# A graph-network and mixture-of-experts kernel on one core: three tiles sent per shared chunk, a later bank wait, a feature split on GpSimd, and constant products on TensorE

## The chip, the cores and the metric

The kernel runs on one core of a Trainium2 chip. The metric is the device time of one execution in microseconds (us); lower is better. TensorE multiplies matrices into PSUM (8 banks), VectorE and ScalarE do elementwise work, GpSimd does elementwise work and issues the indirect DMAs, SyncE issues most plain DMAs. In the profile they are PE (PEld is its weight load), DVE, ACT, POOL and SP.

## The reference

The input x has 6250 rows of 256 features and 106250 edges (src, dst). Cut to what matters:

```python
def gin(h, W1, b1, gamma, beta, W2, b2):
    h = h + segment_sum(h[src], dst)
    h = relu(batchnorm(h @ W1 + b1, gamma, beta))
    return relu(h @ W2 + b2)
h = batchnorm(layernorm(x), g0, b0)
x = x + relu(gin(relu(gin(h, ...a)), ...b))
t = layernorm(x)
shared = gelu(t @ W1s + b1s) @ W2s + b2s
mask = top2_of_8(softmax(t @ Wr))            # normalised weights
routed = sum_e mask[:, e] * (gelu(t @ W1p[e] + b1p[e]) @ W2p[e] + b2p[e])
out = x + shared + routed
```

## The kernel before

The rows are 50 tiles of 125, and two tiles are a chunk (25 chunks). Products in the network part and the router are plain float32; the aggregation and the feed-forward networks split each float32 operand into a high and a low part and add three products.

The stages in order of time: layer norm, turning to features on partitions (`turn`), statistics; first product `first_product` with W1a, with the edge keys made beside it; the aggregation of layer 0, where TensorE sums 30 dense tiles with counted adjacency blocks (`apply`), 20 tiles with gathered rows (`add_slot`, gathers by GpSimd at line 758), and builds the counts (`build_pair`, line 1170); batch norm, `inner_product` and `next_product`; the aggregation of layer 1; batch norm, `last_product` (line 1303), turn and `router`; the routing chain on VectorE (lines 1803 to 1855), which gives each row two positions in a list sorted by expert; the shared network; the experts over blocks of 256 sorted rows.

Every engine runs its own instruction list in order, and semaphores join them. In the shared network, chunk c goes like this. TensorE (`shared(c)`) waits for the features of the chunk, split in parts, and, by `wait_count(pe, ffn_taken, c - 1)`, for the output bank of chunk c - 2 to be read. It makes 48 products into four hidden banks (line 1348), ScalarE makes the gelu and its high part (lines 1064 and 1058), VectorE the low part (`shared_gelu_low`, line 1889), and TensorE the second product in four quarters, each behind its low part, into one of two output banks (line 1363). VectorE adds the bank into TMP and then into X (`add_shared`, lines 1862 and 1865), which counts `ffn_taken` and lets SyncE store the rows.

For the first two chunks GpSimd splits the features (`first_parts`, lines 782 and 784) and makes the low gelu parts (`first_gelu`, line 790), since VectorE is busy with the routing chain. For all others VectorE does both (`feat_parts`, lines 1881 and 1883). Behind the routing chain VectorE does the features of chunk 2, the first four sends and the additions of chunks 0 and 1, then enters its loop over chunks.

A send (`send(i, q)`, lines 1895 to 1898) copies a normalised row tile with its weights and positions into a buffer, after a wait until the scatters that read this buffer before have landed (`scattered[q]`). Three buffers lie in STAGE and the last one in the second half of TMP. In chunks 2 to 13 one send stands behind each low gelu part. GpSimd issues two indirect scatters for each tile (`scatter`, line 808) into `slots` in HBM. When all have landed it loads the first block of slots, which the last shared chunk turns (`turn_slots(0)`), and splits the weights of the first expert (`split_parts`, lines 768 and 770). SyncE loads these weights when the positions are there.

`IOTAL` and `IOTAK` are float16 constants of 128x256 and 128x500 elements, made at the start for the building of the counts.

## Time and profile before

| what | value |
|---|---|
| median of 3 runs | 2307.51 us (2305.26 to 2310.33) |
| the profiled execution | 2308.71 us |
| its span | 2307.0 us |
| TensorE busy | 2165.7 us, 94% |
| VectorE, ScalarE, GpSimd busy | 56%, 53%, 50% |
| mean granted TensorE clock | 0.985 |

The profile is one execution, and its times are counted from the start of the span. An engine's busy time leaves out waits. A TensorE instruction's end is modelled and overlaps the next one's start. The granted clock is a share of full speed, 2.4 GHz; 0.50 is the lower level, 1.2 GHz.

### The profile page before, as it was taken

Reading aid. Unit: us, or ns where it says so; the run is one execution under the profiler, and the core shown is the slowest. Engines: PE = TensorE matmul, PEld = TensorE weight load, DVE = VectorE, ACT = ScalarE, POOL = GpSimd, SP = SyncE. Lnnn points to the kernel's source line nnn. Section 1 sums busy time; section 2 is a strip of 40 time slices with the busy share of each in tenths; the row PEclk is TensorE's granted clock in tenths of the full one; section 3 lists DMA queues with packets and bytes.
Section 4 is the critical chain, followed back from the end, with each engine's and each line's share of the span. In section 5 each row is a group of like instructions: output and inputs, shape, how many; then the busy total and the mean of one; then the engine's idle time right before and its main releaser. Section 6 shows DMA issues by size and latency. Waiting matters only on the chain. (4 is left out here: it accounts for less than half of the span.)

```text
span 2307.0 us, 38557 instructions
## 1 busy us (share of the span) xinstructions
PE 2165.7 (94%) x12788; PEld 1818.0 (79%) x12789; DVE 1285.7 (56%) x3141; ACT 1229.4 (53%) x2176; POOL 1152.6 (50%) x1037
## 2 busy tenths in 40 slices
PE   3799999999989999999998889999999999999997
PEld 2566666666668777777776779999999999999996
DVE  8687777777744333333334875564455555555554
ACT  5676666666634444444443754555544554455443
POOL 4537777777740377777772227871023232233222
PEclk9999999999999999999998999999999999999998
DMA  6478888888875688888887604330223333233222
GB/s 147 140 236 265 264 260 268 268 264 263 260 260 199 216 279 270 277 279 273 276 278 211 151 23 126 104 88 22 72 52 83 78 80 81 46 78 81 46 44 37
DMA packets 188529, 388.88 MB, mean 169 GB/s; under 512 B 31024, under 2 KB 114786, under 8 KB 187531
## 3 DMA queue, kind: packets, MB, share of 16 engines
q0 software_dynamic: 86560, 219.08, 34.4%
q1 hardware_dynamic: 75507, 137.24, 18.9%
q10 hardware_dynamic: 26359, 31.26, 4.1%
q8 instruction: 55, 0.90, 0.2%
q14 instruction: 48, 0.39, 0.1%
HBM read 275.98 MB, written 111.41 MB: 168 GB/s over the span
## 5 line engine op out<-in xcount | busy, mean ns | idle before, releaser
L758 POOL DMA_INDIRECT gathered_parts<-table,gnn x720 | 727.1, 1010 | 413.5 <-issue 182.2
L1234 PE MATMUL PS<-parts,counts 125*125 125x512 f32 x3000 | 903.9, 407 | 6.8 <-ACT counts L965 6.8
L1234 PEld LDWEIGHTS PS<-parts,counts 125*125 125x125 f32 x3000 | 544.4, 187 | 118.3 <-issue 5.1
L1683 DVE TENSOR_SCALAR slot_hot<-gnn 128x125 fp32r<-128x125 f32 x720 | 217.4, 304 | 385.8 <-PE PS L1247 384.2
L835 POOL DMA_INDIRECT out<-H,TOKEN x104 | 189.5, 1822 | 444.7 <-DVE TOKEN L1953 414.9
L1086 ACT ACTIVATE FT<-PS,B 128x256 f32<-128x256 f32 x416 | 174.4, 473 | 300.8 <-PE PS L1403 292.4
L929 ACT CAST staged_counts<-PS 128x500 uint8<-128x500 f32 (+1 forms) x390 | 241.1, 624 | 162.0 <-PE PS L1170 158.2
L1417 PE MATMUL PS<-weight,slot_gelu_parts 128*128 128x512 f32 x832 | 298.1, 400 | 12.9 <-DVE slot_gelu_parts L1933 12.9
L1403 PE MATMUL PS<-slot_feat_parts,weight 128*128 128x256 f32 x2496 | 307.6, 282 | 0.0
L1403 PEld LDWEIGHTS PS<-slot_feat_parts,weight 128*128 128x128 f32 x2496 | 302.7, 189 | 2.3
L1247 PE MATMUL PS<-gathered_parts,slot_hot 128*125 128x512 f32 x720 | 294.7, 409 | 8.7 <-DMA gathered_parts<-table,gnn 8.5
L965 ACT CAST counts<-staged_counts 125x1250 fp32r<-125x1250 uint8 x165 | 203.5, 1236 | 108.3 <-PE PS L1234 102.0
L1419 PE MATMUL PS<-weight,slot_gelu_parts 128*128 128x256 f32 x832 | 232.8, 280 | 0.0
L1933 DVE TENSOR_TENSOR slot_gelu_parts<-FT,slot_gelu_parts 128x512 fp32r<-128x512 f32 x208 | 137.9, 690 | 153.1 <-ACT slot_gelu_parts L1079 153.1
L1417 PEld LDWEIGHTS PS<-weight,slot_gelu_parts 128*128 128x128 f32 x832 | 156.0, 188 | 49.4 <-DVE slot_gelu_parts L1933 14.8
L1247 PEld LDWEIGHTS PS<-gathered_parts,slot_hot 128*125 128x125 f32 x720 | 133.8, 186 | 42.2 <-DMA gathered_parts<-table,gnn 16.7
L1348 PE MATMUL PS<-shared_feat_parts,shared_weight 128*128 128x250 f32 x1200 | 149.5, 285 | 17.0 <-DVE shared_feat_parts L1883 11.9
L1348 PEld LDWEIGHTS PS<-shared_feat_parts,shared_weight 128*128 128x128 f32 x1200 | 145.5, 193 | 19.9 <-DVE shared_feat_parts L1883 14.4
L1064 ACT ACTIVATE H<-PS,B 128x250 f32<-128x250 f32 x200 | 83.0, 468 | 140.9 <-PE PS L1348 137.1
L1419 PEld LDWEIGHTS PS<-weight,slot_gelu_parts 128*128 128x128 f32 x832 | 156.9, 189 | 0.0
L1170 PE MATMUL PS<-window_hot,low_hot 128*128 128x250 f16 x750 | 153.5, 283 | 2.5 <-DVE window_hot L1615 2.1
L1363 PE MATMUL PS<-shared_weight,shared_gelu_parts 128*125 128x256 f32 x1200 | 146.7, 281 | 1.8 <-POOL shared_gelu_parts L790 1.2
(241 smaller groups left out, 2714.8 us busy)
## 6 DMA issues: line engine op xcount, KB each, us to landing
kept_counts<-staged_counts SPq DMA_DIRECT2D x30, 781.2 KB, 5.3
table<-parts SPq DMA_DIRECT2D x50, 448.0 KB
slots<-gnn ACTq DMA_DIRECT2D x54, 265.0 KB, 5.2
H<-slots SPq DMA_DIRECT2D x51, 265.0 KB, 2.7
z<-gnn SPq DMA_DIRECT2D x100, 125.0 KB, 4.0
restaged_counts<-kept_counts SPq DMA_DIRECT2D x15, 781.2 KB, 6.7
staged_counts<-kept_counts SPq DMA_DIRECT2D x15, 781.2 KB, 6.8
gathered_parts<-table,gnn POOLq DMA_INDIRECT x720, 4.3
```

The source lines that it names most:

```text
L758: nc.gpsimd.indirect_dma_start(out=GATHERED[:, q % RING, s % PER, :].bitcast(F32), out_offset=None, in_=tables[layer], in_offset=bass.Indi ...
L835: nc.gpsimd.indirect_dma_start(out=out, out_offset=bass.IndirectOffsetOnAxis(ap=TOKEN[:, h:h + 1], axis=0), in_=SLOTOUT[:, h, :], in_offse ...
L929: nc.scalar.copy(STAGED[tile % 2][:, :, 2 * WIN * p:2 * WIN * p + wide * WIN].rearrange("q h (w d) -> q h w d", d=WIN), count_psum[pair % ...
L965: nc.scalar.copy(A32[0:NODE, BH * b:BH * b + BH, :], staged_counts(layer, tile)[0:NODE, BH * b:BH * b + BH, :]).then_inc(laid_act, 1)
L1086: nc.scalar.activation(GELU_ALL[:, f, :], slot_hidden_psum[f], ACT.Gelu, bias=B1[:, ds(e + 1, 1), f]).then_inc(slot_gelu, 1)
L1234: t = nc.tensor.matmul(sum_psum[0][i % 2], A32[0:NODE, h, :], H2[0:NODE, h, :], start=h == 0, stop=h == TILES - 1)
L1247: nc.tensor.matmul(sum_psum[1][j % 2], HOT[:, n % HOTS, 0:NODE], GATHERED[:, q % RING, s % PER, :], start=k == 0, stop=False).then_inc(slo ...
L1348: t = nc.tensor.matmul(hidden_psum[f], W1S[wp][:, k, f * 128:(f + 1) * 128], SHARED_FEAT[:, xp, k, :], start=k == 0 and n == 0, stop=k == ...
L1403: t = nc.tensor.matmul(slot_hidden_psum[f], W1X[q][wp][:, k, f * 128:(f + 1) * 128], SLOTFEAT[:, xp, k, :], start=k == 0 and n == 0, stop= ...
L1417: nc.tensor.matmul(slot_ffn_psum[:, h, :, :], high, W2XX[q][:, :, f, :], start=f == 0, stop=False)
L1419: t = nc.tensor.matmul(slot_ffn_psum[:, h, 1, :], low, W2X[q][0][:, f, :], start=False, stop=f == NF - 1)
L1683: v.tensor_scalar(HOT[:, n % HOTS, 0:NODE], IOTAN, DREL[:, s:s + 1], None, ALU.is_equal)\
```

## The change

It sends three tiles in each shared chunk instead of four. It makes the features of chunk 2 on GpSimd, lets TensorE wait for the output bank only ahead of the second product, and moves the addition of chunk 1 into VectorE's chunk 2. And it has TensorE issue products of the two constants, 500 columns each, whose results nobody reads: 20 ahead of the first product, 18 ahead of the aggregation of layer 0, 24 behind the aggregation of each layer.

```diff
--- before.py
+++ after.py
@@ -375,7 +375,7 @@
         DOWN = MISC[0:NODE, 40:48]
         assert 7 * TE + 4 * TILES <= WORDS // 2
         S0, S1, S2, S3 = [cut(E_, 7 * TE + i * TILES, [TILES])[0:NODE] for i in range(4)]
-        SEND = 4
+        SEND = 3
         POS32 = sb("POS32", [NODE, SEND, TOPK], I32)
         META = sb("META", [128, 2 * HB, 1 + EXPERTS])
         TOKEN = sb("TOKEN", [128, HB], I32)
@@ -794,8 +794,7 @@
             for c in range(2):
                 for j in range(NF // 2):
                     first_gelu(c, j)
-                if c == 0:
-                    first_parts(1)
+                first_parts(c + 1)
 
 
 
@@ -1181,6 +1180,13 @@
                                              W1A[:, k, :], start=k == 0, stop=k == KD - 1)
                 t.then_inc(h0_made, 1)
 
+            def keep_warm(bank, count):
+
+                for _ in range(count):
+                    nc.tensor.matmul(PS[:, bank, 0:2 * KEYS], IOTAL[:, :, 0], IOTAK[:, :, :].rearrange("p k o -> p (k o)"),
+                                     start=True, stop=True)
+
+            keep_warm(6, 20)
             pe.wait_ge(feat0, CHUNKS)
             pe.wait_ge(gnnw_in, 16)
             for c in range(CHUNKS):
@@ -1220,6 +1226,8 @@
                     pe.wait_ge(any_done, GROUPS * TILES * (layer + 1) + 1)
 
                 pe.sem_inc(applied, 1)
+                if layer == 0:
+                    keep_warm(7, 18)
 
                 def apply(i, h, layer=layer, rows_ready=rows_ready):
                     n = DENSE * layer + i
@@ -1275,6 +1283,7 @@
                         turn_sum(0)
                     for n in range(slot_tiles(g - 6), slot_tiles(g - 5)):
                         turn_sum(1)
+                keep_warm(7, 24)
 
 
                 def inner_product(c, p):
@@ -1337,11 +1346,10 @@
 
             def shared(c):
                 first = isinstance(c, int) and c < 2
-                if first:
+                if isinstance(c, int) and c < 3:
                     pe.wait_ge(first_feat, c + 1)
                 else:
-                    pe.wait_ge(shared_feat, c - 1)
-                wait_count(pe, ffn_taken, c - 1)
+                    pe.wait_ge(shared_feat, c - 2)
                 for f in range(NF):
                     for k in range(KD):
                         for n, (wp, xp) in enumerate(terms):
@@ -1352,6 +1360,7 @@
                         t.then_inc(hidden, 1)
                 if last(c):
                     turn_slots(0)
+                wait_count(pe, ffn_taken, c - 1)
                 for j in range(NF // 2):
                     if first:
                         pe.wait_ge(first_low, NF // 2 * c + j + 1)
@@ -1374,6 +1383,7 @@
             nc.tensor.matmul(PS[0:NODE, 6, 0:TE], TRI[:, :], mask, start=True, stop=True)
             nc.tensor.matmul(PS[:, 7, 0:TE], ONES[0:NODE, :], mask, start=True, stop=True).then_inc(counted, 1)
             shared(1)
+            shared(2)
 
 
             def turn_slots(s):
@@ -1387,7 +1397,7 @@
                                                 SLOTROW[:, h, k * 128:(k + 1) * 128], IDENT[:, :])
                 t.then_inc(slot_turned, 1)
 
-            with pe.Fori(2, CHUNKS - 1) as c:
+            with pe.Fori(3, CHUNKS - 1) as c:
                 shared(c)
             shared(CHUNKS - 1)
 
@@ -1879,7 +1889,7 @@
             def feat_parts(c):
                 dve.wait_ge(hidden, NF // 2 * c)
                 v.tensor_copy(SHARED_FEAT[:, 0, :, :], feat_chunk(c)).then_inc(feat_high, 1)
-                dve.wait_ge(feat_high, c - 1)
+                dve.wait_ge(feat_high, c - 2)
                 v.tensor_tensor(SHARED_FEAT[:, 1, :, :], feat_chunk(c),
                                 SHARED_FEAT[:, 0, :, :].bitcast(F32), ALU.subtract).then_inc(shared_feat, 1)
 
@@ -1909,17 +1919,18 @@
                     keep_meta(0)
                 else:
                     feat_parts(c + 1)
+                if isinstance(c, int) and c == 2:
+                    add_shared(1)
                 add_shared(c)
 
-            feat_parts(2)
             for q in range(SEND):
                 send(0, q)
             dve.wait_ge(send_ready, 3 * SEND)
             add_shared(0)
-            add_shared(1)
 
             sends = TILES // SEND
-            with dve.Fori(2, sends + 1) as c:
+            shared_chunk(2, SEND)
+            with dve.Fori(3, sends + 1) as c:
                 shared_chunk(c, SEND)
             shared_chunk(sends + 1, TILES % SEND)
             with dve.Fori(sends + 2, CHUNKS - 1) as c:
```

## Rows read from the trace of the kernel before

**Rows 1.** Waits, TensorE from 1400, VectorE from 1383 to 1537 us: us, times, longest.
```profile
PE PS L1348 <- DVE shared_feat_parts L1883: 11.7, 10, 3.3
...
DVE TMP L1895 <- DMA slots<-TMP,POS: 13.8, 10, 3.0
```

**Rows 2.** Windows: length, engines' busy us (instructions), clock, DMA share, GB/s.
```profile
1400.17:1413.12 12.95, 12.95 (x97) 12.95 (x97) 6.95 (x20) 6.61 (x13) 9.64 (x9) 0.87 0.36 98
1413.12:1536.59 123.47, 115.14 (x962) 113.32 (x961) 73.44 (x194) 66.09 (x130) 99.38 (x80) 1.00 0.40 106
1571.79:1650.93 79.14, 79.14 (x674) 79.14 (x673) 35.20 (x56) 46.27 (x91) 0.00 (x0) 1.00 0.08 23
```

**Rows 3.** TensorE timeline: start, length, engine, line, what; [idle before, its releaser].
```profile
1372.24 5.92 PE L1363 MATMUL PS<-shared_weight,shared_gelu_parts 128*125 128x256 f32 x48
1383.16 7.41 PE L1348 MATMUL PS<-shared_feat_parts,shared_weight 128*128 128x250 f32 x48 [5.00 <-DVE TMP L1862]
...
1400.17 7.45 PE L1348 MATMUL PS<-shared_feat_parts,shared_weight 128*128 128x250 f32 x48 [3.33 <-DVE shared_feat_parts L1883]
...
1413.12 5.81 PE L1348 MATMUL PS<-shared_feat_parts,shared_weight 128*128 128x250 f32 x48
```

**Rows 4.** TensorE timeline, at and behind the four gaps.
```profile
73.84 17.35 PE L1180 MATMUL PS<-gnn 128*125 128x256 f32 x64 [5.32 <-ACT gnn L892]
...
138.29 0.76 PE L1234 MATMUL PS<-parts,counts 125*125 125x512 f32 x1 [4.88 <-ACT counts L965]
...
149.21 1.17 PE L1234 MATMUL PS<-parts,counts 125*125 125x512 f32 x4
...
150.38 1.17 PE L1234 MATMUL PS<-parts,counts 125*125 125x512 f32 x4
...
687.60 6.66 PE L1285 MATMUL PS<-gnn 128*128 128x250 f32 x16 [6.46 <-ACT gnn L1011]
...
1250.90 10.14 PE L1303 MATMUL PS<-gnn 128*125 128x256 f32 x32 [6.46 <-ACT gnn L1011]
```

**Rows 5.** Windows: the stretches behind three of the gaps.
```profile
1250.90:1257.00 6.10, 6.10 (x15) 4.77 (x16) 1.38 (x2) 1.92 (x4) 0.00 (x0) 0.50 1.08 312
...
687.60:693.70 6.10, 6.10 (x15) 4.96 (x16) 0.87 (x2) 1.92 (x4) 0.00 (x0) 0.50 1.01 431
138.30:144.20 5.90, 5.90 (x21) 3.55 (x21) 4.57 (x16) 5.46 (x8) 2.88 (x2) 0.50 0.56 206
```

**Rows 6.** GpSimd's scatters, line 808: durations, idle time ahead of them, landing.
```profile
L808 POOL DMA_INDIRECT slots<-STAGE,POS x76: 1173/1182/1686, 1382.0 to 1538.0; - x76
...
  issue: 22.0, 72
...
DMA to landing us min/median/max: 3.6/4.0/6.4
```

**Rows 7.** VectorE timeline, 1370 to 1399 us.
```profile
1370.82 0.17 DVE L1843 TENSOR_SCALAR MISC<-MISC 125x8 f32<-125x8 f32 x1
1371.02 1.19 DVE L1844 TENSOR_SCALAR MISC<-MISC 125x8 f32<-125x8 f32 x1
...
1379.73 0.68 DVE L1883 TENSOR_TENSOR shared_feat_parts<-FT,shared_feat_parts 128x500 fp32r<-128x500 f32 x1
...
1390.32 0.65 DVE L1895 TENSOR_SCALAR STAGE<-X,MV,LN 125x256 f32 x1 [0.49 <-DMA slots<-STAGE,POS]
...
1398.05 0.41 DVE L1895 TENSOR_SCALAR TMP<-X,MV,LN 125x256 f32 x1 [2.99 <-DMA slots<-TMP,POS]
```

**Rows 8.** GpSimd timeline, 1361 to 1382 us.
```profile
1361.64 0.95 POOL L782 CAST shared_feat_parts<-FT 128x500 fp32r<-128x500 f32 x1
1362.67 1.25 POOL L784 TENSOR_TENSOR shared_feat_parts<-FT,shared_feat_parts 128x500 fp32r<-128x500 f32 x1
1370.92 5.28 POOL L790 TENSOR_TENSOR shared_gelu_parts<-H,shared_gelu_parts 128x500 fp32r<-128x500 f32 x4 [7.00 <-ACT shared_gelu_parts L1058]
1381.95 1.30 POOL L808 DMA_INDIRECT slots<-STAGE,POS  x1 [5.75 <-DVE POS L1898]
```

## The prediction

> **What bounds the kernel now.** I read the page first: TensorE is busy 94% of the span, so time can come only from stretches where TensorE stands or runs slowly. The change touches two kinds of them. I looked for the first kind in the waits of the shared network's stage, 1350 to 1662 us. From 1400 us to 1537 us TensorE stood 11.7 us in ten waits for VectorE's split of the next chunk's features, and VectorE stood 13.8 us in ten waits for the scatter that reads TMP, the fourth tile's send buffer [rows 1]. The busy time by stretch gives the price: seven chunks without sends take 79.14 us, 11.31 us each, with TensorE never idle; the ten chunks 4 to 13, nearly all with four sends, take 123.47 us, 12.35 each [rows 2]. Chunks 2 and 3 are worse: 1400.17 - 1383.16 = 17.01 us, and 12.95 us. The timeline of TensorE says why [rows 3]: chunk 1 ends at 1378.16 us, chunk 2 starts at 1383.16 behind a wait of 5.00 us for VectorE's first addition into TMP, and chunk 3 at 1400.17 behind 3.33 us. In chunk 3 the first product takes 7.45 us against 5.81 in chunk 4, since the clock is granted at 0.87 over that chunk [rows 2, 3].
>
> The second kind is slow TensorE after an idle gap. Behind the gaps of 4.88, 6.46 and 6.46 us before the sum of layer 0, the inner products and the last products [rows 4] the granted clock is 0.50, that is 1.2 of 2.4 GHz, for 5.9 to 6.1 us [rows 5]. By 6.1 us at half speed, 3.0 us are lost behind a gap, if no other engine sets the pace there.
>
> **The change, part by part.** 1. *Three sends a chunk.* GpSimd issues two scatters a tile, 1.18 us each with 0.31 us between them (22.0 us in 72 pauses) [rows 6]: eight take 11.9 us and a few longer ones of up to 1.69 make it the 12.35. Six cost 9.0 to 9.7 us, below TensorE's 11.31, so chunks 4 to 13 fall to the pace of the undisturbed ones: 123.47 - 10 x 11.31 = 10.4 us. Their number grows: sends now go to chunk 17 instead of 13. I cost the four extra chunks at nothing, since GpSimd's last scatter moves only from 1538.0 [rows 6] to some 1570 us; its load of the first slots and the weight split (20 us) then end near 1595, and the last shared chunk, which needs them, runs at 1635. If that cover were gone, every us of lateness would be paid. What is late next is the landing of the third tile. From issue to landing a scatter takes 4.0 us, at most 6.4 [rows 6]. The sixth issue starts some 9.4 us behind the first send, so it has landed at 13.4 us; its buffer is wanted at 11.3 + 2.8 = 14.1 us. That leaves 0.7 us, and about 0.5 more before TensorE itself would wait for the features.
>
> 2. *Bank wait moved, third chunk's features on GpSimd.* VectorE's two split instructions (the second 0.68 us, together 1.1 [rows 7]) leave its routing chain, the first addition no longer gates chunk 2, and the second addition goes from ahead of the loop to behind the features of chunk 3, where the second product of chunk 3 wants it 6 us later: nothing. GpSimd does the split instead, behind its last gelu part, 1370.92 + 5.28 = 1376.2 us, for 0.95 + 1.25 us as in its like for chunk 1 [rows 8]: ready at 1378.4, where chunk 1's products end. So chunk 2 starts at about 1378.5, 4.7 us earlier. Against this stands GpSimd's split running beside VectorE's routing chain: there an 8-element TENSOR_SCALAR took 1.19 us beside a GpSimd pass where its like took 0.17 [rows 7]. I take 1.1 us of delay for two GpSimd passes (bounds 0 and 2.2), which eats the 1.1 us saved, so the positions, the first send and the first scatter (1381.95 [rows 8]) stay where they are. The Trainium skill, page "Advanced Engine Details and Errata", section "VectorE Performance Modes", says that VectorE's second SBUF port is shared with GpSimd and that the two block each other there. By that rule taken in full for both passes the sum would be 1.1 us less; the row agrees.
>
> With scatters where they are, the second product of chunk 2 (from 1384.2) now meets the landings: VectorE got the first buffer back at 1390.32 [rows 7] and cannot make the second gelu part before 1391. So most of the 4.7 us gained goes into a new wait of TensorE *inside* chunk 2, some 5.5 us behind the first quarter of the product. Not lost is the fourth tile: VectorE stood 2.99 us for it, to 1398.05 [rows 7]; without it the features of chunk 3 are made at 1396.5 and chunk 3 starts at about 1396.8, 3.4 us earlier. The slow clock (1.6 us) stays, since the idle time only moves. Parts 1 and 2 together: 3.4 + 10.4 = 13.8 us. Bounds: 12.5 (landings of 6.4 us in a few chunks) and 18.5 (the first landing comes 4 us behind its issue, so that chunk 2 hardly stalls and the clock stays up).
>
> 3. *Constant products.* No row has this shape. Four 512-column and two 250-column products, 2548 columns, take 150.38 - 149.21 = 1.17 us at full clock [rows 4], so 500 columns cost 0.23 us and 0.46 at half. The page "TensorE: Matmul & The Clock Gate" of the Trainium skill (Part 1) has N/2.4 GHz plus 2.5 ns, 0.21 us for 500; by it each set would be a tenth shorter, and no set would end later. 18, 20 and 24 of them take 4.1, 4.6 and 5.5 us, ahead of gaps of 4.88, 5.32 and 6.46 us [rows 4]: they fit, at full clock.
> - Before layer 0's sum, 18: the slow 5.9 us go, 3.0 at most. But ScalarE is busy 5.46 of these 5.90 us [rows 5] with counts that the built pairs wait for, so I take 1.0 (bounds 0 and 3.0).
> - Behind layer 0, 24: TensorE works without a stop after the gap while VectorE has 0.87 and ScalarE 1.92 of 6.10 us [rows 5]: the full 3.0 us (2.0 to 3.1).
> - Behind layer 1, 24: 3.0 are there, but the DMA share is 1.08 in the same stretch [rows 5], with the x and z pieces the next chunks need. I take 1.5 (0 to 3.5).
> - At the start, 20: here the clock reads 1.00, yet 64 products take 17.35 us [rows 4] where 16 at half clock take 6.66; 64 at full would take 13.3. TensorE is slow for the first 6 us. So the constant products start slow too: 13 at 0.46, the rest at 0.23, some 7.6 us into a gap of 5.32. They end 2.3 us late, and the first product then runs fast at once, which is worth 3.0: 0.7 us net (bounds -3.9, if they stay slow to the end and warm nothing, and 2).
>
> All of it moves the work behind it forward, since TensorE has no other long gap up to each next stage. Sum: 13.8 + 1.0 + 3.0 + 1.5 + 0.7 = 20.0 us. The profiled execution took 2308.7 us (span 2307.0): 2288.7. The median of the runs shown is 1.2 us below that execution: 2287.5.
>
> **The rivals.** *Third tile late:* if landings take about 5.7 us in the send chunks instead of 4.0, the 1.2 us of slack is used up and TensorE waits 0.5 us in each of 14 chunks, 7 us: 2294.5. For it: 6.4 us occurs. Against: the median is 4.0 with more scatters a chunk than after. Chance 0.08. *Constant products do not hold the clock:* part 3 gives nothing, and the set at the start costs up to 3.9 us: 2308.7 - 13.8 + 3.9 - 1.2 = 2297.6. For it: no row shows such products, and at the start the recorded clock does not show the slow stretch at all. Against: behind all three later gaps the clock came back while TensorE worked on [rows 4, 5]. Chance 0.10. *Everything flows:* the first landing is early, and the gains before the sum and behind layer 1 come in full: 5 + 2 + 1.5 more, 2279. Chance 0.14. *Slower:* the landing becomes the loop's limit. A wait for the third tile sets chunks 4 to 17; above a period of 11.31 + 20/14 = 12.7 us the whole gain is gone. That takes landings beyond 4.0 + 1.2 + 1.4 = 6.6 us each time, above the largest seen; at 7.5 us the time would be 2307.5 + 14 x 0.9 = 2320. Chance 0.05.
>
> **How the numbers follow.** Forecast 0.63, the rivals 0.08, 0.10, 0.14 and 0.05. Time 2287.5, the likeliest case. The range 2279 to 2298 reaches to the second and third rival and leaves out the slower one and the tails. A difference of 0.2%, 4.6 us, is about what a measurement can tell from none. Faster by more 0.91, within it 0.04, slower 0.05.
>
> **What would show it.** Right: TensorE's starts of chunks 14 to 17 lie 11.3 us apart; VectorE's wait for TMP is gone but perhaps in chunk 2; chunk 2 starts near 1378.5 less the shift of the earlier stages; in chunk 2 the second product is broken by some 5.5 us; the granted clock is 1.00 behind the layer sums; the stage behind layer 0 begins at the same distance from it and runs 3 us shorter. Wrong: a wait for the third send buffer in most chunks; 0.50 behind the constant products; the first product starting over 3 us later than 73.8 us; the last shared chunk waiting for the first slots.

## The result and the profile after

The changed kernel takes 2287.86 us (median of 4 runs, 2286.86 to 2290.63) against 2308.92 us of the kernel before (median of 4, 2305.26 to 2310.34) beside it. The ratio is 0.9917, with an interval of 0.9905 to 0.993: faster by 0.8%, clear of the noise. The forecast was 2287.5 us. The profiled execution took 2286.86 us. The same kernel was run again later, as e12, beside the kernel before (2306.27 us): 2289.94 us, ratio 0.9924 (0.9909 to 0.994).

The head of the page of the changed kernel:

```profile
span 2285.1 us, 38723 instructions
...
PE 2167.6 (95%) x12874; PEld 1814.0 (79%) x12875; DVE 1284.0 (56%) x3139; ACT 1228.1 (54%) x2176; POOL 1139.0 (50%) x1039
```

TensorE is busy 2167.6 us (before 2165.7), though it has 86 more products to make. These take 19.5 us (the timeline below), so everything else keeps it busy 17.6 us less. The starts in TensorE's timeline split the 21.9 us between the two spans:

| stretch | before | after | difference | predicted |
|---|---|---|---|---|
| start to first product | 73.8 | 74.9 | +1.1 | +2.3 |
| first product to sum of layer 0 | 64.5 | 59.9 | -4.6 | -3.0 |
| sum of layer 0 to first inner product | 549.3 | 548.2 | -1.0 | -1.0 |
| first inner product to sum of layer 1 | 90.6 | 87.6 | -3.0 | -3.0 |
| sum of layer 1 to first product of `last_product` | 472.7 | 473.5 | +0.8 | 0 |
| first product of `last_product` to chunk 0 | 99.1 | 94.7 | -4.4 | -1.5 |
| chunk 0 to chunk 4 | 63.1 | 59.8 | -3.3 | -3.4 |
| chunk 4 to first expert product | 249.6 | 239.3 | -10.3 | -10.4 |
| first expert product to end | 644.3 | 647.2 | +2.9 | 0 |

The waits of the changed kernel, TensorE from 1335 and VectorE from 1372, both to 1560 us (us, times, longest), against [rows 1]:

```profile
PE PS L1372 <- DVE shared_gelu_parts L1899: 6.5, 1, 6.5
...
PE PS L1356 <- POOL shared_feat_parts L784: 0.5, 1, 0.5
...
DVE STAGE L1905 <- DMA slots<-STAGE,POS: 7.1, 1, 7.1
...
DVE TMP L1905 <- DMA slots<-TMP,POS: 0.7, 1, 0.7
```

The ten waits for the features and the ten for TMP are gone. One long wait for a landing is left, 7.1 us of VectorE, and one of 6.5 us of TensorE behind it. TensorE's timeline of the changed kernel, chunks 2 to 4, against [rows 3]:

```profile
1367.47 5.86 PE L1356 MATMUL PS<-shared_feat_parts,shared_weight 128*128 128x250 f32 x48 [0.52 <-POOL shared_feat_parts L784]
1373.17 1.59 PE L1372 MATMUL PS<-shared_weight,shared_gelu_parts 128*125 128x256 f32 x12
1381.25 6.21 PE L1372 MATMUL PS<-shared_weight,shared_gelu_parts 128*125 128x256 f32 x36 [6.49 <-DVE shared_gelu_parts L1899]
1387.29 5.81 PE L1356 MATMUL PS<-shared_feat_parts,shared_weight 128*128 128x250 f32 x48
...
1398.60 5.81 PE L1356 MATMUL PS<-shared_feat_parts,shared_weight 128*128 128x250 f32 x48
```

Chunk 2 starts right behind chunk 1, 12.5 us behind chunk 1's start instead of 17.0, and then its second product breaks behind the first quarter for 6.49 us. So chunk 3 comes 19.8 us behind chunk 2, where it came 17.0 behind. The timelines of VectorE and of GpSimd in the changed kernel show what holds it, against [rows 6 to 8]:

```profile
1365.45 2.40 DVE L1863 TENSOR_TENSOR edge_arena<-edge_arena 125x400 f32<-125x400 f32 x2
...
1380.05 0.41 DVE L1905 TENSOR_SCALAR STAGE<-X,MV,LN 125x256 f32<-125x256 f32 x1 [7.12 <-DMA slots<-STAGE,POS]
```

```profile
1364.93 0.95 POOL L782 CAST shared_feat_parts<-FT 128x500 fp32r<-128x500 f32 x1
1365.96 1.46 POOL L784 TENSOR_TENSOR shared_feat_parts<-FT,shared_feat_parts 128x500 fp32r<-128x500 f32 x1
1371.02 1.24 POOL L807 DMA_INDIRECT slots<-STAGE,POS  x1 [3.61 <-DVE POS L1908]
```

The landing over all scatters of the changed kernel:

```profile
DMA to landing us min/median/max: 3.6/4.1/7.5
```

The first scatter starts at 1371.02 us and the first buffer is free at 1380.05, 9.0 us later; before it was 1381.95 and 1390.32, 8.4 us. Counted from the start of chunk 1, the first scatter comes 0.3 us later than before (16.0 us against 15.7) and the free buffer 1.0 us later (25.1 against 24.1). In the windows of the changed kernel (length, busy us of each engine, granted clock, DMA share, GB/s), against [rows 2, 5]:

```profile
110.00:113.50 3.50, 3.33 (x16) 2.26 (x15) 3.41 (x7) 3.19 (x7) 0.00 (x0) 1.00 0.48 146
134.75:140.60 5.85, 4.69 (x26) 2.59 (x27) 5.07 (x18) 5.85 (x10) 2.13 (x2) 1.00 0.55 202
683.02:689.10 6.08, 6.08 (x29) 5.42 (x30) 1.80 (x5) 2.62 (x6) 0.00 (x0) 1.00 1.03 438
1244.07:1250.20 6.13, 5.26 (x23) 4.29 (x24) 3.32 (x6) 2.89 (x6) 0.00 (x0) 1.00 1.15 323
...
1256.00:1262.00 6.00, 5.64 (x13) 4.46 (x14) 3.12 (x9) 2.37 (x5) 0.00 (x0) 0.50 1.26 249
1367.47:1387.29 19.82, 13.33 (x96) 13.12 (x97) 10.90 (x33) 6.60 (x13) 12.21 (x10) 0.83 0.57 178
1381.25:1387.29 6.04, 6.04 (x36) 6.04 (x37) 4.53 (x12) 0.00 (x0) 4.82 (x4) 0.69 0.28 73
1387.29:1398.60 11.31, 11.31 (x98) 11.31 (x97) 6.85 (x17) 6.61 (x13) 6.72 (x6) 1.00 0.40 109
1398.60:1511.67 113.07, 113.07 (x963) 113.07 (x961) 66.15 (x170) 66.10 (x130) 75.63 (x61) 1.00 0.35 94
```

Chunks 4 to 13 (the last row) take 113.07 us, 11.31 each, with TensorE never idle. Chunk 3 takes 11.31 us at a clock of 1.00, where it took 12.95 at 0.87. The slow stretch now lies in chunk 2: behind the wait of 6.49 us, 36 products take 6.04 us at a clock of 0.69, where 48 take 5.8 at full clock. The clock behind the three later gaps is 1.00 instead of 0.50, though it falls to 0.50 once more from 1256 us. TensorE's timeline at the gaps, against [rows 4]:

```profile
69.38 5.12 PE L1186 MATMUL PS<-IOTAK,iota_low 128*128 128x500 f16 x20
74.90 18.27 PE L1179 MATMUL PS<-gnn 128*125 128x256 f32 x80 [0.40 <-ACT gnn L891]
...
129.71 3.96 PE L1186 MATMUL PS<-IOTAK,iota_low 128*128 128x500 f16 x18
134.75 0.46 PE L1242 MATMUL PS<-parts,counts 125*125 125x512 f32 x1 [1.08 <-ACT counts L964]
...
676.39 5.23 PE L1186 MATMUL PS<-IOTAK,iota_low 128*128 128x500 f16 x24
683.02 3.62 PE L1294 MATMUL PS<-gnn 128*128 128x250 f32 x16 [1.41 <-ACT gnn L1010]
...
1237.44 5.22 PE L1186 MATMUL PS<-IOTAK,iota_low 128*128 128x500 f16 x24
1244.07 3.69 PE L1312 MATMUL PS<-gnn 128*125 128x256 f32 x16 [1.40 <-ACT gnn L1010]
...
1256.36 6.55 PE L1312 MATMUL PS<-gnn 128*125 128x256 f32 x16 [4.01 <-ACT gnn L1010]
```

Every set ends ahead of its gap's end. The products behind are faster from the first one on: 16 in 3.62 us instead of 6.66 behind layer 0, and 80 in 18.27 us at the start, 0.23 each, where 64 took 17.35, 0.27 each.

### The profile page after: what moved, and what is told of

Read it like the earlier page. It is cut to its first block and busy times, and to the rows that moved or that the text cites. A ratio compares the mean times of both kernels' runs of the same rounds, so it can differ in the third digit from the quotient of the medians.

```text
span 2285.1 us, 38723 instructions
## 1 busy us (share of the span) xinstructions
PE 2167.6 (95%) x12874; PEld 1814.0 (79%) x12875; DVE 1284.0 (56%) x3139; ACT 1228.1 (54%) x2176; POOL 1139.0 (50%) x1039
## 5 line engine op out<-in xcount | busy, mean ns | idle before, releaser
L1693 DVE TENSOR_SCALAR slot_hot<-gnn 128x125 fp32r<-128x125 f32 x720 | 222.5, 311 | 382.2 <-PE PS L1255 380.6
L834 POOL DMA_INDIRECT out<-H,TOKEN x104 | 172.7, 1660 | 464.7 <-DVE TOKEN L1964 439.6
L1255 PE MATMUL PS<-gathered_parts,slot_hot 128*125 128x512 f32 x720 | 295.1, 410 | 10.4 <-DMA gathered_parts<-table,gnn 10.4
L1372 PEld LDWEIGHTS PS<-shared_weight,shared_gelu_parts 128*125 128x125 f32 x1200 | 145.0, 187 | 9.0 <-DVE shared_gelu_parts L1899 6.7
```

Source lines behind the costliest of these rows:

```text
L834: nc.gpsimd.indirect_dma_start(out=out, out_offset=bass.IndirectOffsetOnAxis(ap=TOKEN[:, h:h + 1], axis=0), in_=SLOTOUT[:, h, :], in_offse ...
L1255: nc.tensor.matmul(sum_psum[1][j % 2], HOT[:, n % HOTS, 0:NODE], GATHERED[:, q % RING, s % PER, :], start=k == 0, stop=False).then_inc(slo ...
L1372: t = nc.tensor.matmul(ffn_psum[:, ds(c % 2, 1), i, :], SHARED_GELU[:, xp, f, i * NODE:(i + 1) * NODE], W2S[wp][:, f:f + 1, :], start=i == ...
L1693: v.tensor_scalar(HOT[:, n % HOTS, 0:NODE], IOTAN, DREL[:, s:s + 1], None, ALU.is_equal)\
```

## The experiments

All stages of all runs, from the starts in TensorE's timeline of each profile, in us. The columns: front, first product to sum of layer 0; mid, first inner product to sum of layer 1; late, first product of `last_product` to chunk 0; chunks 1 to 4; 4 to 14; 0 to 24; experts, first expert product to the end; the span; and the ratio of the times to the kernel before on the same chip. The ratios rest on 4 to 10 executions of each changed kernel and 4 to 16 of the kernel before. "Before" and "after" are the two profiles read above.

| run | front | mid | late | 1-4 | 4-14 | 0-24 | experts | span | ratio (95%) |
|---|---|---|---|---|---|---|---|---|---|
| before | 64.5 | 90.6 | 99.1 | 46.9 | 123.5 | 300.9 | 644.3 | 2307.0 | 1 |
| after | 59.9 | 87.6 | 94.7 | 43.6 | 113.1 | 287.3 | 647.2 | 2285.1 | 0.9917 (0.9905 to 0.993) |
| e1 | 60.4 | 87.6 | 95.7 | 45.5 | 124.9 | 301.6 | 647.4 | 2301.9 | 0.9978 (0.9967 to 0.9989) |
| e2 | 63.6 | 90.2 | 97.0 | 43.9 | 113.1 | 287.7 | 645.8 | 2292.9 | 0.9935 (0.9911 to 0.9958) |
| e3 | 59.9 | 87.6 | 95.3 | 46.5 | 124.1 | 301.8 | 643.7 | 2294.5 | 0.9963 (0.9948 to 0.9978) |
| e4 | 59.7 | 87.6 | 95.7 | 43.5 | 113.0 | 287.1 | 647.0 | 2285.6 | 0.991 (0.989 to 0.993) |
| e5 | 64.8 | 87.5 | 97.7 | 43.7 | 113.1 | 287.5 | 646.0 | 2291.7 | 0.9936 (0.9917 to 0.9956) |
| e6 | 60.3 | 87.5 | 95.2 | 44.2 | 113.0 | 287.8 | 643.9 | 2283.2 | 0.9911 (0.9889 to 0.9933) |
| e7 | 59.9 | 87.6 | 94.5 | 42.1 | 117.3 | 290.1 | 644.9 | 2284.5 | 0.9931 (0.9909 to 0.9953) |
| e8 | 61.9 | 87.6 | 97.4 | 43.7 | 113.1 | 287.4 | 642.1 | 2284.9 | 0.9902 (0.988 to 0.9924) |
| e9 | 59.9 | 87.5 | 98.9 | 42.7 | 113.1 | 286.5 | 647.9 | 2288.2 | 0.9909 (0.9896 to 0.9923) |
| e10 | 63.0 | 90.5 | 98.4 | 42.4 | 113.0 | 286.1 | 643.9 | 2290.9 | 0.9928 (0.9913 to 0.9942) |
| e11 | 59.9 | 87.6 | 97.4 | 43.3 | 113.0 | 287.0 | 641.8 | 2282.1 | 0.989 (0.9875 to 0.9905) |
| e12 | 59.8 | 87.6 | 95.0 | 44.1 | 113.3 | 287.9 | 647.4 | 2287.0 | 0.9924 (0.9909 to 0.994) |

**e1: four sends again.** The changed kernel with one line back as it was.

```diff
-        SEND = 3
+        SEND = 4
```

> The changed kernel with four sends a chunk again; all else as changed. My theory (GpSimd's eight scatters set the pace of the send chunks): the ten or so chunks that send four tiles fall back to about 12.35 us each, VectorE waits for TMP in most of them, and the time is 9 to 11 us above the changed kernel, near 2298. Rival (the early chunks were late because of the bank wait, and once it is moved the pace comes back by itself): chunks stay at 11.3 us and the time is within 3 us of the changed kernel. Second rival (more sends a chunk end the sends earlier and free VectorE): no slower at all.

Measured: 2302.12 us. Chunks 4 to 13 take 124.9 us, and the waits of the kernel before are back (TensorE, then VectorE, from 1380 to 1560 us):

```profile
PE PS L1356 <- DVE shared_feat_parts L1893: 10.9, 11, 1.6
...
DVE TMP L1905 <- DMA slots<-TMP,POS: 14.3, 11, 2.0
```

By the ratios that is some 14 us above the changed kernel, more than the 9 to 11 expected: chunks 4 to 13 take 11.9 us longer, chunks 1 to 3 another 1.8, and the first chunks behind the sends 0.5. The first rival, that the pace comes back by itself, falls.

All the rest of the change, constants included, is worth 0.0022 of the time with four sends (4.1 us in the medians). The shared network takes 301.6 us, as before.

**e2: no constant products.** The changed kernel without the three calls of `keep_warm`.

```diff
-            keep_warm(6, 20)
...
-                if layer == 0:
-                    keep_warm(7, 18)
...
-                keep_warm(7, 24)
```

> The changed kernel without any of the constant products. By the prediction they are worth 6.2 us (0.7 + 1.0 + 3.0 + 1.5). By the milestones of the two traces they are worth 11.2 us up to the start of the shared network (1350.0 against 1338.8). The first says 2294, the second 2299. In the trace the second says: the aggregation of layer 0 starts near 138.3 us, not 134.8, and the last products behind layer 1 start at half clock.

Measured: 2293.79 us. This is what the prediction's price gives (2294), not the 2299 of the milestones. Its shared network keeps the gain (287.7); front and mid fall back by 3.7 and 2.6 us.

**e3: constant products only.** The kernel before with `keep_warm` and its three calls.

```diff
+            keep_warm(6, 20)
...
+                if layer == 0:
+                    keep_warm(7, 18)
...
+                keep_warm(7, 24)
```

> The kernel before with the constant products alone. If the two kinds of gain are independent, this one and the changed kernel without constants add up to the whole 19 to 21 us: the shared network starts at 1339, and the time is 10 to 12 us below before, near 2297. A rival in which an earlier start only meets a later wait (the same chunk pace set by GpSimd) gives the same here, since nothing in the shared network waits for anything from before it but the first weights; if they were late, the gain would be below 8.

Measured: 2297.97 us against 2306.24, 8.3 us less, where 10 to 12 were expected; the interval reaches 3.5 us to either side. Front and mid are those of the changed kernel to 0.1 us, the shared network takes 301.8. So by stages the two halves of the change are separate: e2 holds one, e3 the other.

**e4: the third chunk's features on VectorE.** The changed kernel with the features of chunk 2 made as before, but the bank wait still moved.

```diff
-                first_parts(c + 1)
+                if c == 0:
+                    first_parts(1)
...
+            feat_parts(2)
             for q in range(SEND):
```

> The changed kernel with the features of chunk 2 split on VectorE again, behind the routing chain and ahead of the first sends; three sends and the moved bank wait stay. If the chunk 2 stretch is bound by the landing of the first scatter, then chunk 2 starts 3 to 4 us later but its product meets landings only about 1 us later, so that chunk 3 starts 0 to 2 us later: the time is within 2 us of the changed kernel. If an early chunk 2 is worth what its start shows (4.5 us), the time is 4 to 5 us above.

Measured: 2286.5 us. Chunk 2 starts at 14.3 us behind chunk 1 instead of 12.5, chunk 3 comes 17.9 us behind it instead of 19.8, and chunks 1 to 4 take 43.5 against 43.6 us. Where the split is done makes no difference: what is gained ahead of chunk 2 is waited for inside it. The first scatter lies 15.7 us behind the start of chunk 1, as before, against 16.0 with the split on GpSimd.

**e5: no set ahead of the first product.**

```diff
-            keep_warm(6, 20)
```

> The changed kernel without the first 20 constant products, ahead of the first product. The prediction gave them 0.7 us. The traces give 4.6 us: in the kernel before, the aggregation began 64.45 us after the first product, in the changed one 59.85, and the slow clock was gone both from 73.8 to 79.8 us and from 110 to 113 us. If the second is theirs, the aggregation starts 3 to 4 us later here, with a clock of 0.5 somewhere near 110 us, and the time is 3 to 4 us above the changed kernel. If the dip near 110 us was only chance, it is 1 to 2 us.

Measured: 2291.02 us, and its front takes 64.8 us, 4.9 more than after. The windows of e5 show where:

```profile
74.50:80.00 5.50, 5.50 (x16) 4.49 (x17) 0.69 (x1) 2.36 (x5) 5.17 (x5) 1.00 0.00 0
110.00:113.50 3.50, 3.50 (x13) 2.79 (x13) 0.17 (x1) 1.59 (x3) 0.00 (x0) 0.59 0.38 118
```

The same two in the changed kernel (the second stands above):

```profile
74.90:80.40 5.50, 5.50 (x25) 4.47 (x26) 1.84 (x4) 3.96 (x8) 5.25 (x4) 1.00 0.22 63
```

Without the set TensorE makes 16 instructions in 5.5 us instead of 25, at a recorded clock of 1.00 in both, and 36 us later it meets a stretch at 0.59 with 13 instead of 16 in 3.5 us. The kernel before has 0.51 there, behind a gap of 2.13 us:

```profile
108.80 0.40 PE L1170 MATMUL PS<-window_hot,low_hot 128*128 128x250 f16 x2 [2.13 <-DVE window_hot L1615]
...
110.00:113.50 3.50, 3.50 (x13) 2.78 (x12) 1.82 (x4) 1.84 (x7) 0.00 (x0) 0.51 0.18 59
```

The set does not decide this fall alone. All profiles have the gap of 2.1 us near 108 us. Behind it the clock falls in three of the four without the set (before, e2, e5) and in one of the ten with it, e8. The windows of e10, without the set, and of e8, with it:

```profile
110.00:113.50 3.50, 3.50 (x20) 2.83 (x18) 2.17 (x4) 2.93 (x9) 0.00 (x0) 1.00 0.25 82
```

```profile
106.00:110.00 4.00, 3.33 (x10) 2.66 (x10) 0.62 (x2) 1.59 (x3) 0.00 (x0) 0.57 0.50 155
```

The front tells the two effects apart: 63.0 us in e10, with the slow start alone, and 61.9 in e8, with the fall alone, against 59.8 with neither (e12). So the set at the start is worth some 3.2 us of the front, and the fall costs some 2.0 us where it comes.

**e6: no set behind layer 1.**

```diff
-                keep_warm(7, 24)
+                if layer == 0:
+                    keep_warm(7, 24)
```

> The changed kernel without the 24 constant products behind layer 1. Prediction: they are worth 1.5 us, since the z and x pieces come at the pace of the DMA. The traces say 4.4 us from the end of layer 1 to the shared network. If the pieces set the pace (VectorE waited 2.57 us and ScalarE 2.59 us for them in the changed kernel), these waits vanish here as TensorE comes later and the loss is 1 to 2.5 us; if the slow clock also comes back behind the later gaps, it is 3.5 to 4.5 us.

Measured: 2285.29 us, no slower than the change. The late stage takes 95.2 us without the set, and 94.5 to 98.9 us in the ten profiles that have it (97.0, 98.4 and 99.1 in e2, e10 and before, which have no set). So the 4.4 us that the first pair of profiles shows in this stage can't be put down to the set. The set does work on the spot: in the first 10 us of the stage the mean granted clock is 1.00 in all ten profiles with it and 0.70 to 0.80 in the four without. What moves the stage comes later: over the whole of it the clock is 0.95 or 0.96 in the six profiles with the set that take 94.5 to 95.7 us, and 0.91 to 0.93 in the four that take 97.3 to 98.9 (e5, e8, e9, e11). In e6 it is 0.93.

**e7: the first expert's weights later.** SyncE holds back the 2 MB load that starts with the first positions, until nine tiles are sent. SyncE stores the output behind this load on the same list, so the stores of the first chunks are held back with it.

```diff
             sp.wait_ge(filled, 16 * HB * DENSE)
+            sp.wait_ge(send_ready, 9 * SEND)
             load_expert(sp, 0, 0, expert_in[0])
```

> The changed kernel with SyncE's load of the first expert's weights (2 MB) held back until the first nine tiles are sent, behind chunk 2. My theory: this load shares the DMA engines with the first scatters and makes the first land 7.5 us behind its issue instead of 4; without it VectorE gets its buffer back 2.5 to 4 us earlier, the 6.49 us wait of TensorE in chunk 2 shrinks to 3 or 4 us, and the time is 2.5 to 4 us below the changed kernel. Rival: the first scatter is slow for a reason of its own (first use of that queue behind a pause), and nothing moves.

Measured: 2289.79 us, ratio 0.9931, so not the 2.5 to 4 us below the changed kernel that were expected. VectorE's first wait for a landing is 3.92 instead of 7.12 us, with two more behind it:

```profile
1375.86 0.41 DVE L1906 TENSOR_SCALAR STAGE<-X,MV,LN 125x256 f32<-125x256 f32 x1 [3.92 <-DMA slots<-STAGE,POS]
...
1378.72 0.41 DVE L1906 TENSOR_SCALAR STAGE<-X,MV,LN 125x256 f32<-125x256 f32 x1 [1.67 <-DMA slots<-STAGE,POS]
...
1382.11 0.41 DVE L1906 TENSOR_SCALAR TMP<-X,MV,LN 125x256 f32<-125x256 f32 x1 [2.25 <-DMA slots<-TMP,POS]
```

From 1368 to 1392 us the landing takes 4.0 us, at most 4.5, against 4.6 and at most 7.5 in the changed kernel. So traffic on SyncE's list does stretch the landings. Two things are gone from there: the 2 MB load, issued at 1369.3 us in the changed kernel, and the output stores of 250 KB each that follow from 1372.6 us. The run does not tell which does how much. But chunk 3 comes only 1.5 us earlier (18.4 us behind chunk 2 instead of 19.8), and chunks 4 to 13 pay 4.2 us when the load and four stores come (landings then take up to 7.9 us). TensorE's timeline of e7 shows it in chunk 4:

```profile
1408.78 2.92 PE L1373 MATMUL PS<-shared_weight,shared_gelu_parts 128*125 128x256 f32 x12 [2.49 <-DVE shared_gelu_parts L1900]
```

**e8: the second bias earlier.** GpSimd loads it when the last hidden bank is made, not when the shared network is finished.

```diff
-            pool.wait_ge(ffn_done, CHUNKS)
+            pool.wait_ge(hidden, NF // 2 * CHUNKS)
             pool.dma_start(B2X, b2p.partition_broadcast(128)).then_inc(b2_in, 16)
```

> The changed kernel with the 1 MB load of the experts' second biases issued when the last hidden product of the shared network is made, instead of behind its last output product. The first expert block waits for that load: 4.08 us of idle TensorE in the changed kernel and 2.32 before, with the clock at half behind the longer one. The load comes 5.8 us earlier here; theory: the wait is gone, and the time is 3.5 to 5.5 us below the changed kernel. Rival: the wait is really for the gelu chain of the first block, and at most 1 us goes.

Measured: 2283.82 us, and the experts take 642.1 us instead of 647.2: the wait is gone, the stage gives the 3.5 to 5.5 us expected, and the rival falls. The interval of its ratio (0.988 to 0.9924) overlaps those of the changed kernel, so the whole time alone would not show it. The first expert products behind the load, in TensorE's timeline, first in the kernel before:

```profile
1671.35 0.50 PE L1417 MATMUL PS<-weight,slot_gelu_parts 128*128 128x512 f32 x1 [2.32 <-DVE slot_gelu_parts L1933]
```

in the changed kernel:

```profile
1648.32 0.79 PE L1427 MATMUL PS<-weight,slot_gelu_parts 128*128 128x512 f32 x1 [4.08 <-DVE slot_gelu_parts L1944]
```

and in e8:

```profile
1648.94 0.48 PE L1427 MATMUL PS<-weight,slot_gelu_parts 128*128 128x512 f32 x1
```

The windows of the 6 us from these products on, first of the kernel before, then of the changed one:

```profile
1671.35:1677.35 6.00, 6.00 (x35) 5.28 (x36) 3.12 (x6) 2.29 (x2) 0.00 (x0) 1.00 0.67 221
```

```profile
1648.32:1654.32 6.00, 6.00 (x27) 5.21 (x28) 3.12 (x6) 2.66 (x2) 0.00 (x0) 0.76 0.39 123
```

This is where the +2.9 us in the last row of the first table lies. The issue rows give the 1 MB load of the bias 5.7 us to landing before and 7.5 us after, so TensorE's wait grew from 2.32 to 4.08 us; and behind the longer wait the clock is 0.76 and 27 instructions are done instead of 35. All fourteen profiles fall into the same three groups. No wait (e8, e11): 641.8 and 642.1 us. A wait of 1.87 to 2.63 us with the clock at 1.00 behind it (before, e3, e6, e7, e10): 643.7 to 644.9. A clock of 0.72 to 0.76 behind it, with waits of 2.34 and 2.54 us (e2, e5) or of 3.59 to 4.08 (after, e1, e4, e9, e12): 645.8 to 647.9.

**e9: chunk 2 sends behind its features.** In chunk 2 alone, the three sends stand behind the low gelu parts and the features of chunk 3.

```diff
                     feat_parts(c + 1)
+                if behind:
+                    for j in range(tiles):
+                        send(c - 1, j)
+                    dve.wait_ge(send_ready, 3 * (SEND * (c - 1) + tiles))
...
-            shared_chunk(2, SEND)
+            shared_chunk(2, SEND, behind=True)
```

> The changed kernel with the three sends of chunk 2 put behind the chunk's gelu parts and the split of the next features, instead of between them; the other chunks stay. Theory: the 6.5 us wait of TensorE in chunk 2 is VectorE standing for the landing of the first scatter with the gelu parts queued behind it. With the sends last in the chunk, the step from chunk 2 to chunk 3 falls from 19.9 us to 11.3 or 11.5; the sends and two additions are then late for the low parts of chunk 3, which gives back 2 to 4 us there. Net 4 to 6 us below the changed kernel. Rival: the landings are late enough that chunk 3 pays it all back, and the start of chunk 4 stays where it was, 43.6 us behind chunk 1's start.

Measured: 2285.64 us; on the same chip the changed kernel (e12) took 2289.94, with ratios of 0.9909 and 0.9924 whose intervals overlap. Chunk 2 now runs through in 11.4 us, and chunk 3 takes 18.9. TensorE's timeline of e9:

```profile
1382.16 5.81 PE L1356 MATMUL PS<-shared_feat_parts,shared_weight 128*128 128x250 f32 x48
1391.44 4.75 PE L1372 MATMUL PS<-shared_weight,shared_gelu_parts 128*125 128x256 f32 x24 [3.47 <-DVE shared_gelu_parts L1899]
1397.61 1.68 PE L1372 MATMUL PS<-shared_weight,shared_gelu_parts 128*125 128x256 f32 x12 [1.42 <-DVE shared_gelu_parts L1899]
```

Chunks 1 to 4 take 42.7 us against 43.6 and 44.1 in the two profiles of the changed kernel: about 1 us of the wait's 6.5, and not the 4 to 6 expected. So nearly the rival's case holds: chunk 3 pays back all but 1 us, and the rest of the 4.3 us between the two medians can't be put down to the edit. This order moves the wait and does not remove it: the first landing is late here too.

**e10: three sends alone.** The kernel before with three sends, and with the addition of chunk 1 in VectorE's chunk 2. It has to go there, since that addition overwrites TMP's half, which holds the third tile now being sent.

```diff
-        SEND = 4
+        SEND = 3
...
+                if isinstance(c, int) and c == 2:
+                    add_shared(1)
                 add_shared(c)
...
-            add_shared(1)
...
-            with dve.Fori(2, sends + 1) as c:
+            shared_chunk(2, SEND)
+            with dve.Fori(3, sends + 1) as c:
```

> The kernel before with three sends a chunk alone. The addition of chunk 1 moves into chunk 2 with it, since tile 3 is now sent there and must be sent before its rows are added to; the bank wait and the features of chunk 2 stay as before, and there are no constant products. From the runs so far the earlier start of chunk 2 is worth nothing: with four sends in the changed kernel the shared network took 301.6 us from first to last chunk, as in the kernel before (300.9), and the features on VectorE again cost nothing (287.1 against 287.3). So I expect 287 to 289 us here, and 11 to 14 us below before. If the moved bank wait is worth the 3 us that remain of chunk 2's late start, it is 290 to 292.

Measured: 2290.78 us against 2306.27, ratio 0.9928: 15.5 us less, more than the 11 to 14 expected. The shared network takes 286.1 us, below the expected 287 to 289; the 290 to 292 of a bank wait worth its 3 us falls. The bank wait is where it was, 4.5 us where it was 5.0 (TensorE's waits of e10, 1365 to 1560 us, whole):

```profile
PE PS L1348 <- DVE TMP L1862: 4.5, 1, 4.5
PE PS L1363 <- DVE shared_gelu_parts L1889: 0.5, 1, 0.5
```

Yet chunks 1 to 4 take 42.4 us, less than the 43.6 to 44.1 in the six profiles with three sends, the moved wait and the split (after, e2, e5, e6, e8, e12): TensorE waits 4.5 us ahead of chunk 2, and then no wait breaks the chunk, which takes 13.6 us with a slow clock at its start (its first product takes 7.38 us).

**e11: e8 and e9 together.**

```diff
-            pool.wait_ge(ffn_done, CHUNKS)
+            pool.wait_ge(hidden, NF // 2 * CHUNKS)
...
-            shared_chunk(2, SEND)
+            shared_chunk(2, SEND, behind=True)
```

> The changed kernel with the sends of chunk 2 behind the features and the early load of the second biases, together. The two waits lie in different stages, so the gains should add: 4 to 6 and 2 to 5 us, 6 to 10 us below the changed kernel run beside it.

Measured: 2281.28 us (2278.69 to 2284.36), ratio 0.989 (0.9875 to 0.9905); the changed kernel beside it 2289.94. Its experts take 641.8 us, as in e8; its chunks 1 to 4 take 43.3. It is the fastest of all here. It lies 8.7 us below the changed kernel in the medians on one chip, in the expected 6 to 10 but more than the 5.6 us of the expert stage and the 0.8 of chunks 1 to 4; the late stage, 97.4 against 95.0, stands on the other side.

**e12: the changed kernel again**, with no edit, to see how far its stages move by themselves.

> The changed kernel once more, on the same chip as the three others, to see how far its stages move between profiles. The shared network from first to last chunk should again take 287.3 us within 0.5; the stage from the last products of layer 1 to the shared network took 94.5 to 97.7 us in seven profiles with the same instructions, so I expect it anywhere in that span; the time 18 to 21 us below before.

Measured: 2289.94 us, 16.3 us below before, less than the 18 to 21 expected. Front, mid, late, 0-24 and experts are within 0.6 us of the first profile; 0-24, at 287.9, is just outside the 0.5 us expected. The late stage is the one that does not keep still over the runs: e8, e9 and e11, with the same instructions up to there, have 97.4, 98.9 and 97.4.

## Why the prediction held, point by point

**Three sends, chunks 4 to 13: right.** The step said 123.47 - 10 x 11.31 = 10.4 us; it measured 10.4. In the kernel before, GpSimd never stood for more than 0.3 us between its scatters from 1413 to 1536 us; the larger part of its waits there, whole:

```profile
POOL slots L808 <- issue: 17.1, 56, 0.3
```

So issuing set the pace. e10 shows that the number of sends alone does it and e1 that nothing else does. The third tile's landing was never late in these chunks: VectorE has no wait for TMP or STAGE behind chunk 2. The rival *Third tile late* and the *Slower* one fall with that. The sends to chunk 17, costed at nothing, cost nothing: from chunk 14 to the first expert product it took 126.1 us before and 126.2 after.

**Up to chunk 3: the sum right, two steps wrong.** The forecast had chunk 2 start 4.7 us earlier (4.5 measured), a broken second product with 5.5 us of wait (6.49) and chunk 3 3.4 us earlier; it came 1.7 us earlier by the distance from chunk 1 (32.3 us instead of 34.0). The step that failed is "With scatters where they are": it took over the free first buffer of the kernel before, 24.1 us behind the start of chunk 1. It came at 25.1. Of this 1.0 us, 0.3 are a later first scatter and 0.7 a longer landing. e7 shows where part of the landing's length comes from: SyncE's 2 MB load, which starts with the positions, and the stores behind it stretched landings to 7.5 us, where they take at most 4.5 without them. I had the 6.4 us as a bound and did not ask what flows beside the first scatters. The other failed step is "The slow clock (1.6 us) stays, since the idle time only moves": it moved with the idle time. The 36 products behind the wait in chunk 2 ran at 0.69, so chunk 3 started 7.2 us behind the free buffer, where 6.5 were forecast, and chunk 3 itself ran at 1.00 in 11.31 us, 1.6 less than before. That 3.3 us stand where 3.4 were forecast is luck: 1.7 us lost to these two things met 1.6 us given back.

**The moved bank wait and GpSimd's split: worth nothing.** The forecast's 3.4 us up to chunk 3 came from the dropped fourth tile alone, and the runs show as much: with three sends the other two edits add nothing. e4 without the split is as fast as the change, and e10 without either has chunks 1 to 4 in 42.4 us, 1.2 us shorter than the change (one profile). The 4.5 us ahead of chunk 2 come back as a wait inside it. The two GpSimd passes do hold up VectorE: its pair of 400-element instructions took 2.40 us, where it took 1.06 before. That is 1.3 us of delay against 1.1 us saved, where I took 1.1 against 1.1, and the first scatter came 0.3 us later; chunks 1 to 4 hardly differ, 43.5 us in e4 and 43.6 in the change. The row that I took the price from was not a clean one: beside the same GpSimd pass, two other 8-element instructions of VectorE took 0.17 us each (1372.25 and 1373.65 us), so not every instruction is held.

**The set at the start: right in sign, its term too small.** 0.7 us net was the forecast, in bounds of -3.9 to 2. e5 has 4.9 us in the front less 0.4 for the later first product, some 4.5; over all profiles the sum of layer 0 starts at 137.3 to 139.3 us without the set (before, e2, e5, e10) and at 133.6 to 136.4 with it, 3.2 us in the means. Two things were missed. The set does not end 2.3 us late: 20 products took 5.12 us, since only the first few ran slow, and the first product started 1.1 us later than in the first profile before; over all profiles it starts at 73.8 to 74.5 us without the set and at 73.7 to 75.8 with it. And the clock's fall at 110 us, 0.51 to 1.00, went too in this pair. I had not looked for it, though a gap of 2.13 us stands ahead of it; e10 and e8 show that it can stay away without the set and come with it. So some 3 us of the term are the slow start's, and the rest goes with a fall that no run ties to the set for certain.

**The other sets.** Ahead of the sum of layer 0: 1.0 forecast, 1.0 measured (549.3 to 548.2), with 18 products that fit. e2 has 548.5 and e10 549.2 with no set, against 548.2 or 548.3 in every run with it, so the set is worth between 0.3 and 1.1 us. Behind layer 0: 3.0 forecast, 3.0 measured, and it shows in every run with the set (87.5 or 87.6) and in none without (90.2 to 90.6). Behind layer 1: 1.5 forecast, 4.4 in the first pair, but e6 is no slower without it, and the stage moves by 4 us with a granted clock that falls again later in it, why in some profiles more than in others no run shows. This term stays open. In the changed kernel the clock did come back at 1244 us and fell to 0.50 again at 1256, behind a wait of 4.01 us for x and z pieces, so a part is given back on the spot. The rival *Constant products do not hold the clock* falls.

**The price of one product:** 0.23 us by the nearest rows. 24 took 5.22 us, 0.218 each. The Trainium skill, page "TensorE: Matmul & The Clock Gate", Part 1, gives N/2.4 GHz plus 2.5 ns, which makes an estimate of 0.211 us for 500 columns; the trace stands nearer to it than to my row.

**Unforeseen: the first expert block, +2.9 us.** "All of it moves the work behind it forward" was the step, and it left out that a load whose landing ends a wait doesn't keep its length. e8 shows the place and the price, 5.3 us from 647.4 (e12) to 642.1. What made the landing 7.0 to 7.5 us in five profiles and 5.0 to 6.1 in the others isn't settled. The five (after, e1, e4, e9, e12) all have the moved bank wait, and the three profiles without it (before, e3, e10) are all short, but so are others with it: e6 has 5.7 us and differs from the change only far ahead. Whether e6's speed comes from there (643.9 in the experts, 3.3 less than after) or from its missing set can't be told from it.

So the time was right partly by luck, because errors met: the start gave about 3 us more than I summed, the late stage 3 more in the first profile, and the expert block took 3 back.

**Do the parts add up?** Three sends alone give 0.0072, constants alone 0.0037, together 0.0109; the change gives 0.0083 and 0.0076. The gap is 6 to 8 us of time, each interval reaches 3 to 4 us to either side, and 3.3 us of it is the expert block, short in e3 and e10 and long in both profiles of the change. The rest is within what these runs can tell.

## What to carry to other kernels

A wait that stands ahead of a stage is worth removing only if the engine that ends it isn't waited for again one step later: here VectorE, held by a late landing, took the 4.5 us back inside the chunk, and the gain came from the loop in which GpSimd's issue time (eight scatters and their pauses, at least 11.9 us) had passed TensorE's pace (11.31 us). Where a loop's wait names the last of many buffers, count the issuing engine's instructions a round before anything else. And read the rate of the work (products a us), not the recorded clock alone, behind each idle gap, the start included, and fill a gap with constant products that end before it does.

## What was not expected of the hardware

- The recorded clock says 1.00 at the start while 16 instructions take 5.5 us, and again 1.00 while 25 do (e5 and after). Only the rate shows the slow stretch.
- The same gap of 2.1 us near 108 us has a fall of the clock to about half behind it in four profiles (before, e2, e5, e8) and none in ten. Three of the four lack the constant products at 69 us, but e10 lacks them too and has no fall. What decides it no run shows.
- Behind the wait for the bias the clock was 0.72 after a gap of 2.34 us (e2) and 1.00 after one of 2.63 us (e7): the gap's length alone did not decide.
- A 2 MB plain load and the plain stores behind it stretched indirect scatters from 4.0 us to landing (at most 4.5) to 4.6 (at most 7.5).
- A 1 MB load of one bias row to all partitions took between 5.3 and 7.5 us to land at the same place of the program, over twelve profiles.
